# Set-up stretches of a residual stack of eight stages: loads merged and split over two queues, bias parts made by rows, statistics in halves

**Profile.** One profiled execution on the slowest core, in us unless ns is written; L12 is line 12 of the kernel. 1 busy time (PEld: TensorE's weight loads), 2 busy tenths in 40 slices (PEclk: granted clock), 3 DMA queues, 4 the chain that ended last, 5 costly groups with the idle time before them and its releaser, 6 DMA issues. The chain is left out here.

```text
span 7499.1 us, 189244 instructions
## 1 busy us (share of the span) xinstructions
PE 5942.4 (79%) x79720; PEld 4358.3 (58%) x79720; DVE 4808.3 (64%) x16917; ACT 2869.8 (38%) x4943; POOL 1029.7 (14%) x924
## 2 busy tenths in 40 slices
PE   4454568898878788888799688888888888888887
PEld 3343446666656577777577456556555565565565
DVE  6777964544558766666544586576675765775864
ACT  2221224444434311111112255456455554554553
POOL 1113522212210200000000110110111111011101
PEclk7667778998989755555699898999999989999988
DMA  1000000000000000000000000000000000000000
GB/s 34 1 0 3 1 30 1 1 1 1 1 5 2 6 3 3 3 3 4 24 1 1 19 2 2 11 2 2 11 2 7 6 2 7 6 2 11 2 2 15
DMA packets 61233, 44.78 MB, mean 6 GB/s; under 512 B 22521, under 2 KB 56125, under 8 KB 60227
## 3 DMA queue, kind: packets, MB, share of 16 engines
q1 hardware_dynamic: 60355, 32.26, 1.6%
HBM read 30.14 MB, written 2.10 MB: 4 GB/s over the span
## 5 line engine op out<-in xcount | busy, mean ns | idle before, releaser
L261 DVE TENSOR_REDUCE peak<-ps 128x8 f32<-128x1024 f32 (+1 forms) x832 | 817.0, 1024 | 261.2 <-PE ps L183 260.4
L303 ACT ACTIVATE e<-ps,H_lowT_c 77x1024 f32<-77x1024 f32 x384 | 405.2, 1104 | 266.4 <-PE ps L207 266.4
L303 ACT ACTIVATE e<-ps,H_lowT_s 128x1024 f32<-128x1024 f32 x384 | 406.7, 1110 | 249.0 <-PE ps L207 249.0
L221 PEld LDWEIGHTS ps<-e,H_vt 128*32 128x32 f32 (+1 forms) x12288 | 323.8, 113 | 259.1 <-ACT e L303 143.2
L221 PE MATMUL ps<-e,H_vt 128*32 128x128 f32 (+1 forms) x12288 | 438.9, 284 | 23.6 <-DVE xs L281 17.7
L2483 POOL TENSOR_TENSOR H_rstd<-H_veps,neghalf 128x4 f32<-128x4 f32 (+1 forms) x146 | 160.8, 1101 | 2123.9 <-DVE H_veps L2479 2123.9
L207 PE MATMUL ps<-H_qr,H_km 32*128 32x128 f32 (+1 forms) x12288 | 430.1, 279 | 0.0
L207 PEld LDWEIGHTS ps<-H_qr,H_km 32*128 32x128 f32 (+1 forms) x12288 | 415.7, 172 | 16.1 <-issue 3.0
L311 ACT ACTIVATE oT<-ps 128x512 f32<-128x512 f32 x416 | 248.4, 597 | 360.3 <-PE ps L221 360.3
L2181 ACT ACTIVATE F_rz<-F_gsum 128x32 f32<-128x32 f32 x256 | 58.6, 229 | 822.8 <-DVE F_gsum L2119 822.8
L183 PE MATMUL ps<-H_km,H_qr 32*128 32x512 f32 (+1 forms) x3072 | 350.8, 524 | 0.0
(11 more groups left out here) (650 smaller groups left out, 13804.4 us busy)
## 6 DMA issues: line engine op xcount, KB each, us to landing
G_w<-in_L_ffn_w SPq DMA_DIRECT2D x16, 256.0 KB
H_f<-in_L_xcond_f_w SPq DMA_DIRECT2D x12, 256.0 KB
H_nw<-in_L_xcond_n_w SPq DMA_DIRECT2D x21, 128.0 KB, 2.1
A_cond<-in_cond SPq DMA_DIRECT2D x1, 2048.0 KB
out_x<-x_all SPq DMA_DIRECT2D x1, 2048.0 KB, 8.7
ctx_rows<-in_ctx SPq DMA_DIRECT2D x1, 1232.0 KB
D_wq<-in_L_xcond_attn_wq SPq DMA_DIRECT2D x2, 512.0 KB
D_wk<-in_L_xcond_attn_wk SPq DMA_DIRECT2D x2, 512.0 KB
```

What stands on the lines that cost most here:

```text
L221: last = nc.tensor.matmul(ps[PAD_COLS * s:PAD_COLS * (s + 1), FLAT, r * S:(r + 1) * S], vt_of(u)[0:keys, QUAD * r + s, :], e[0:keys, half, ...
L261: last = nc.vector.tensor_reduce(peak[:, HL * half:HL * (half + 1)], view, AX.X, ALU.max, negate=True)
L303: nc.scalar.activation(e[0:keys, half, :], ps[0:keys, AGAIN[half]:AGAIN[half] + 2, :].rearrange("p b t -> p (b t)"), ACT.Exp, bias=low(u) ...
```

**Starting point.**

| what | value |
|---|---|
| time, median of 3 runs | 7483.62 us (7473.76 to 7487.52) |
| time of the profiled execution | 7501.0 us |
| its span | 7499.1 us |
| granted TensorE clock, mean over the span | 0.838 of full speed |
| TensorE (matmul) busy | 5942.4 us, 79% |
| VectorE busy | 4808.3 us, 64% |
| ScalarE busy | 2869.8 us, 38% |
| GpSimd busy | 1029.7 us, 14% |
| DMA, all queues | 44.78 MB, mean 6 GB/s |
| busiest slice for DMA (the first of 40) | 34 GB/s |
| TensorE clock by slice | between 5 and 9 tenths |

**Task.**

```python
x = x + _L0_xcond_ref(cond_1024, ctx_1024, _layernorm(x), ...)   # slot attention, 3 iterations
x = x + _L0_ffn_ref(_layernorm(x), ...)                          # product-key experts
x = x + _L1_xcond_ref(_layernorm(x), cond_1024, ctx_1024, ...)   # block: two attentions, gated feed-forward
x = x + _L1_ffn_ref(_layernorm(x), ...)                          # attention and 8 experts
x = x + _L2_xcond_ref(_layernorm(x), ctx_1024, cond_1024, ...)   # GRU over 128 steps with attention
x = x + _L2_ffn_ref(_layernorm(x), ...)                          # 8 experts, the best 2 per token
x = x + _L3_xcond_ref(_layernorm(x), cond_1024, ctx_1024, masks, ...)  # 6 layers
x = x + _L3_ffn_ref(_layernorm(x), ...)                          # ternary weights
```

**Patch.** Five set-up stretches and one helper are altered:

- Start: the first stretch (ident, ctx, x, own_row, condT) and that of the slot stage become one; the slot stage's loads are issued by ScalarE's queue. VectorE waits for the two small bias loads alone before it makes the bias parts.
- `bias_rows`: all three rows of the tile do the same subtraction with a factor of their own (`taken`, 0 or -1 for each row), so that row 0 keeps the first part, row 1 the second and row 2 the rest: six steps in place of nine (eight without a copy of the source).
- Block stage: bias rows and the small loads of the norms on ScalarE's queue; the bias parts are made before the wait for GpSimd's power.
- Attention and experts: the fill of `vt` goes from VectorE to GpSimd.
- Experts: w2 and the bias rows on ScalarE's queue, w1 and b1 on SyncE's; the bias parts wait for the bias rows alone.
- Layers: the first layer's weights are loaded in the stretch of the tables and masks (that stretch and the next become one); the statistics go in two halves of 16 tiles; the fill of `vt` goes to GpSimd.

```diff
         def bias_rows(step, wide, src):
             n = wide.shape[1]
...
+            left, part, at = bias_raw[:, 0:n], bias_part[:, 0, 0:n], wide[0:3, :]
             step(nc.vector.memset(wide, 0.0))
-            if src is not None:
-                step(nc.vector.tensor_copy(raw, src))
-            step(nc.vector.tensor_copy(hi, raw))
-            step(nc.vector.tensor_tensor(raw, raw, hi, ALU.subtract))
-            step(nc.vector.tensor_copy(mid, raw))
-            step(nc.vector.tensor_tensor(raw, raw, mid, ALU.subtract))
-            step(nc.vector.tensor_scalar(at, hi, ident[0:3, 0:1], None, ALU.mult))
-            step(nc.vector.scalar_tensor_tensor(out=at, in0=mid, scalar=ident[0:3, 1:2], in1=at, op0=ALU.mult, op1=ALU.add))
-            step(nc.vector.scalar_tensor_tensor(out=at, in0=raw, scalar=ident[0:3, 2:3], in1=at, op0=ALU.mult, op1=ALU.add))
+            step(nc.vector.tensor_copy(part, src))
+            step(nc.vector.scalar_tensor_tensor(out=left, in0=part, scalar=taken[:, 0:1], in1=src, op0=ALU.mult, op1=ALU.add))
+            step(nc.vector.tensor_copy(part, left))
+            step(nc.vector.scalar_tensor_tensor(out=left, in0=part, scalar=taken[:, 1:2], in1=left, op0=ALU.mult, op1=ALU.add))
+            step(nc.vector.tensor_copy(at, left))
...
# start and slot stage, one stretch
+                        sp.dma_start(ident[:], dram["ident"]).then_inc(sem["loaded"], 16)
+                        sp.dma_start(ctx_tm, dram["ctx_1024"].rearrange("b t d -> t b d")).then_inc(sem["loaded"], 16)
+                        sp.dma_start(x_all[:], dram["x"].rearrange("b t d -> t b d")).then_inc(sem["loaded_q"], 16)
+                        sp.dma_start(own_row[:], dram["own_row"]).then_inc(sem["loaded_q"], 16)
+                        sp.dma_start(condT[:], dram["condT"]).then_inc(sem["loaded_q"], 16)
...
+                    @block.scalar
+                    def _(act):
+                        act.dma_start(bu_raw[:], dram["L0_xcond_bu"].partition_broadcast(3)).then_inc(sem["small_loaded"], 16)
+                        act.dma_start(b2_raw[:], dram["L0_xcond_b2"].partition_broadcast(3)).then_inc(sem["small_loaded"], 16)
...
+                        for n in names:
+                            act.dma_start(w[n][:], dram["L0_xcond_" + n]).then_inc(sem["small_q"], 16)
+                        act.dma_start(cond_bc[:], dram["cond_1024"].rearrange("b d -> (b d)").partition_broadcast(128)).then_inc(sem["small_q"], 16)
+                        for n in cols:
+                            act.dma_start(col[n][:], dram["L0_xcond_" + n].unsqueeze(1)).then_inc(sem["small_q"], 16)
+                        act.wait_ge(sem["small_q"], 16 * (n_loads - 2))
                         nc.scalar.activation(row["q_logsig"][:], row["q_logsig"][:], ACT.Exp)
...
# block stage
+                        dve.wait_ge(sem["small_loaded"], 16 * len(rows_first))
+                        for a in (1, 2):
+                            bias_rows(step, wa[a, "bo"][:], wa[a, "bo_raw"][:])
+                        bias_rows(step, b2[:], b2_raw[:])
                         dve.wait_ge(sem["rstd_ready"], 1)
...
# attention and experts
-                        step(nc.vector.memset(vt[:], 0.0))
-                        nc.vector.memset(vt[:, :, :, :, HD:HP], 1.0)
...
+                        step = Steps(pool, sem["pool_step"])
+                        step(nc.gpsimd.memset(vt[:], 0.0))
+                        nc.gpsimd.memset(vt[:, :, :, :, HD:HP], 1.0)
                         pool.wait_ge(sem["var_ready"], 1)
...
# experts
+                        sp.dma_start(wg[:], dram["L2_ffn_gate_w"]).then_inc(sem["loaded"], 16)
+                        for x in range(EXPERTS):
+                            sp.dma_start(w1[:, x, :], dram["L2_ffn_w1"][x]).then_inc(sem["loaded"], 16)
...
+                        for x in range(EXPERTS):
+                            act.dma_start(w2[:, x], dram["L2_ffn_w2"][x].rearrange("(c p) n -> p c n", p=D), allow_slow_non_contiguous=True).then_inc(sem["small_q"], 16)
+                        act.wait_ge(sem["small_q"], 16 * EXPERTS)
...
-                        dve.wait_ge(sem["loaded"], 16 * len(loads))
+                        dve.wait_ge(sem["small_loaded"], 16 * len(rows_first))
                         bias_rows(step, bg[:], bg_raw[:])
                         bias_rows(step, b2[:], b2_raw[:])
...
# layers
+                    PARTS = [slice(0, B // 2), slice(B // 2, B)]
...
+                        loads = first_loads(0)
+                        for dst, src in loads:
+                            sp.dma_start(dst, src, allow_slow_non_contiguous=True).then_inc(sem["small_q"], 16)
+                        sp.wait_ge(sem["small_q"], 16 * len(loads))
...
+                        for part in PARTS:
+                            step(row_statistics(lambda u: x_all[:, u, :], range(part.start, part.stop)))
+                            row_moments(step, part)
+                        for i, part in enumerate(PARTS):
+                            dve.wait_ge(sem["rstd_ready"], i + 1)
+                            for u in range(part.start, part.stop):
+                                last = normalised(y_all[:, u, :], x_all[:, u, :], u)
+                            step(last)
+                            step(row_statistics(lambda u: y_all[:, u, :], range(part.start, part.stop)))
+                            row_moments(step, part)
...
+                        step = Steps(pool, sem["pool_step"])
+                        step(nc.gpsimd.memset(vt[:], 0.0))
+                        nc.gpsimd.memset(vt[:, :, :, :, HD:HP], 1.0)
+                        for r in range(4):
+                            row_deviations(pool, r, PARTS[r % 2])
```

More of the change, by code:

```diff
@@ L51 @@
     "gates_summed", "h_high", "h_middle", "h_low", "c_high", "c_middle", "c_low", "w_high", "w_low", "den_done", "later_ready",
-    "limits_found", "limits_turned", "limits_folded", "limits_spread", "scales_ready", "reset_done", "kept",
+    "small_loaded", "small_q", "limits_found", "limits_turned", "limits_folded", "limits_spread", "scales_ready", "reset_done", "kept",
 ]
@@ L112, in build @@
         bias_raw = sb("bias_raw", [3, EXPERTS * D])
-        bias_part = sb("bias_part", [3, 2, EXPERTS * D], BF16)
+        bias_part = sb("bias_part", [3, 1, EXPERTS * D], BF16)
+        taken = sb("taken", [3, 2])
         ps = ctx.enter_context(nc.psum_tensor("ps", [128, 8, 512], F32))
@@ L324, in small_scalar, with bias_rows @@
                 meanwhile(units, 0)
-        def bias_rows(step, wide, src=None):
+        def bias_rows(step, wide, src):
             n = wide.shape[1]
-            raw, hi, mid, at = bias_raw[:, 0:n], bias_part[:, 0, 0:n], bias_part[:, 1, 0:n], wide[0:3, :]
+            left, part, at = bias_raw[:, 0:n], bias_part[:, 0, 0:n], wide[0:3, :]
             step(nc.vector.memset(wide, 0.0))
-            if src is not None:
-                step(nc.vector.tensor_copy(raw, src))
-            step(nc.vector.tensor_copy(hi, raw))
-            step(nc.vector.tensor_tensor(raw, raw, hi, ALU.subtract))
-            step(nc.vector.tensor_copy(mid, raw))
-            step(nc.vector.tensor_tensor(raw, raw, mid, ALU.subtract))
-            step(nc.vector.tensor_scalar(at, hi, ident[0:3, 0:1], None, ALU.mult))
-            step(nc.vector.scalar_tensor_tensor(out=at, in0=mid, scalar=ident[0:3, 1:2], in1=at, op0=ALU.mult, op1=ALU.add))
-            step(nc.vector.scalar_tensor_tensor(out=at, in0=raw, scalar=ident[0:3, 2:3], in1=at, op0=ALU.mult, op1=ALU.add))
+            step(nc.vector.tensor_copy(part, src))
[3 more added lines that the diff above has]
+            step(nc.vector.tensor_copy(at, left))
         def lay_bias(out, wide):
@@ L354, in split @@
             return nc.vector.tensor_tensor(part(2), rest_, part(1), ALU.subtract)
[L356 to L392, removed]
         gram = sb("gram", [D, D + 1])
@@ L434, in _ @@
                     def _(sp):
[L435 to L438, removed]
+                        sp.dma_start(ident[:], dram["ident"]).then_inc(sem["loaded"], 16)
[3 more added lines that the diff above has]
+                        sp.dma_start(condT[:], dram["condT"]).then_inc(sem["loaded_q"], 16)
+                        sp.wait_ge(sem["loaded_q"], 16 * 3)
+                        sp.wait_ge(sem["small_q"], 16 * (n_loads - 2))
+                    @block.scalar
+                    def _(act):
+                        act.dma_start(bu_raw[:], dram["L0_xcond_bu"].partition_broadcast(3)).then_inc(sem["small_loaded"], 16)
+                        act.dma_start(b2_raw[:], dram["L0_xcond_b2"].partition_broadcast(3)).then_inc(sem["small_loaded"], 16)
                         for n in wide:
@@ L441, in _ @@
                             src = src.rearrange("a b d -> (a b d)") if n.startswith("q_") else src
[L442 to L450, removed]
+                            act.dma_start(row[n][:], src.partition_broadcast(128)).then_inc(sem["small_q"], 16)
```

(130 more changed lines are left out.)

**Effect.** The edit saved 0.95% of the run time.

The changed kernel takes 7411.93 us (median of 5 runs, 7400.15 to 7416.22) against 7483.62 us: 71.7 us less, ratio 0.9905 with an interval of 0.9891 to 0.9919 (about 61 to 82 us).

The account below looks back on a forecast made before the run. The prediction took the barrier-closed set-up stretches, ended by the last load or VectorE step, as what the change shortens. Its terms, 16 + 3 + 7.5 + 8 + 13 + 13 + 2 = 62.5 us less, gave 7421 us, range 7400 to 7446.

Parts of the forecast that it names:

- comes off the total almost in full: Set-up stretches, each closed by a barrier with TensorE idle: what is cut there shortens the total, as nothing parallel hides it.
- The start: Start: merged loads land at about 25 us, statistics begin near 27 us in place of 43.09 us: about 16 us less.
- The block stage: Block stage: three bias chains move into VectorE's wait for GpSimd's power: about 7.5 us less.
- attention and experts: Attention and experts set-up: a fill goes from VectorE to GpSimd, three chains lose about 4 us: 8 us less.
- The product keys: Product keys set-up: two bias chains go from nine steps to six and lose a third of their work: about 3 us.
- The experts: Experts set-up: bias chains run during the weight load and two queues spare some issue time: about 13 us less.
- The layers' set-up: Before the layers: the weight load overlaps and halves hide most of VectorE's first wait: about 13 us less.
- The doubt that GpSimd's fill might hold up the first power: Layers' set-up: GpSimd's fill may delay its first power; no size of its own, within the about 13 us.
- the six bias chains inside the layers: Inside the six layers: the six bias chains give perhaps 2 us.
- a way to a slower end: A later slice's granted TensorE clock falls from 9 to 5 tenths, costing 120 us: about 7541 us; chance of slower 0.02.

**Why the prediction was right, and where it was not.**

**The cause.** The time fell by 71.7 us because the six set-up stretches, in which TensorE is busy for 16.5 of 233.7 us and a barrier waits for the slowest engine, became 62.6 us shorter by the traces (233.7 to 171.1 us). All of the change but the bias chain inside the layers (the VectorE steps that make the three bfloat16 parts of a layer's bias) brought 59.4 us in the time (7427.6 against 7487.0 us; 50 to 77 us by the interval), so this part comes off the total almost in full, as predicted. A second, smaller cause was missed: the shorter bias chain inside the layers, alone, made the kernel before 25.0 us faster (7462.0 against 7487.0 us; 15 to 35 us by the interval).

**The start, 16 us predicted, 15.0 us measured.** Two stretches became one, so that all loads run together and the bias parts are made meanwhile. The last load released ScalarE at 26.5 us, estimated at 25. All bytes still had to come, and the small work hid beneath.

**The block stage, 7.5 predicted and 7.7 measured; attention and experts, 8 and 9.0.** In the block stage the bias chains were to move into VectorE's wait for GpSimd's power; in the other the fill of `vt` was to go to GpSimd, and the chains were to get shorter. Three bias chains fitted into the 5.4 us that GpSimd's power takes, since the new helper had also made them shorter, 5.1 us in all. The fill on GpSimd took 3.51 us beside VectorE's statistics and slowed neither. The Trainium skill, "SBUF — State Buffer", Who interferes with whom, states that a VectorE instruction with at most one input from SBUF and outside its two-port modes does not contend with GpSimd; the trace agrees: the statistics of 16 tiles took 3.19 us beside the fill in the layers' set-up and 3.18 us behind it.

**The product keys, 3 predicted, 4.2 measured.** Only the two bias chains are shorter here. They gave 3.0 us (8.65 to 5.64 us), as predicted. The rest lies ahead of them: TensorE's first matmul, which waits for the last small load, came 7.36 us behind the first load before and 5.86 us after. Why is open.

**The experts, 13 predicted, 11.4 measured.** The bias chains were to run during the load, and a second queue was to spare issue time. The bias chain left the path, but the two queues bought little. In the kernel before, from the first load to VectorE's release by the weights:

```profile
3658.37:3677.50 19.13, 0.00 (x0) 0.00 (x0) 1.41 (x10) 0.00 (x0) 1.03 (x1) 0.59 0.89 221
```

In the changed kernel, from the first load to the end of the last transfer, just ahead of the barrier:

```profile
3618.54:3636.60 18.06, 0.00 (x0) 0.00 (x0) 7.45 (x22) 0.00 (x0) 1.03 (x1) 0.59 0.94 234
```

The DMA engines were busy 0.89 of 19.13 us at 221 GB/s, and then 0.94 of 18.06 us at 234 GB/s. So the weights bound this stretch, 9 us beyond the chains. The Trainium skill, "DMA: Bandwidth & Descriptors", Issuing engines are not separate DMA queues, says that transfers started by several engines run on the same 16 DMA engines and that only issue time is saved; the trace agrees, with about 1 us gained.

**The layers' set-up, 13 predicted, 15.3 measured.** The first weights were to load beside the tables, the statistics to go in halves, and GpSimd to fill `vt`. The doubt that GpSimd's fill might hold up the first power was not borne out: the fill was through when the variances of the first half came, and GpSimd still idled 0.83 us for them.

**The term that was far too small: the six bias chains inside the layers, priced at 2 us.** The prediction gave this price without a working; it is a third of a microsecond per layer. The chain stands between two attentions where TensorE waits for VectorE. Its direct price is one microsecond in each layer (3.94 to 2.97 us), so 6 us. The rest is what follows: TensorE idles behind the chain (3.11 us before, 2.14 us after), the granted clock falls to 0.50, and TensorE, busy 29.27 of 30 us, works on at 1.2 GHz, in some layers for over 40 us. Over eight traces, four with each chain, the drop behind the old chain lasted 41 to 44 us in ten of 24 layers, the one behind the short chain 34 us in five of 24, and never longer; in all other layers it lasted 10 to 14 us. With the old chain the six layers took 3146, 3164, 3154 and 3116 us, with the short one 3127, 3108, 3116 and 3108 us. That the long drops got shorter stands in every one of these traces that has any; that they also got rarer is likely and not shown. The prediction named the clock only as a way to a slower end.

**What stays open.** 59.4 and 25.0 us make 84.4 us, 12.7 us more than the medians show for the whole change. The intervals of the parts (50 to 77 and 15 to 35 us) leave room for that, and the first layer may count in both: it took 526.8 and 526.7 us in the two traces with the old set-up and the old chain, and 512.6 to 516.5 us in the six with either or both of them new, so that either part alone brings these 10 to 14 us and the two together bring them once. On one trace of most kernels this is argued, not shown. A kernel with all of the change, its set-up filled up again to 236.8 us, took 7449.6 us, 33.5 us under the kernel before: 8.5 us beyond the 25.0 us of the chain, though the two intervals (29 to 65 and 15 to 35 us) overlap. In its trace the stage with the GRU steps, which the change does not touch, was shorter too:

```profile
2487.94:3643.94 1156.00, 954.52 (x25219) 815.50 (x25219) 791.37 (x5023) 218.46 (x800) 47.57 (x34) 0.51 0.02 4
```

It took 1156.0 us against 1162.7 to 1166.4 us in the seven other traces; why is open. Seen from the changed kernel, the 65.7 us of set-up put back (171.1 to 236.8 us) cost only 37.7 us in the time. By the traces the layers (3108.5 against 3126.9 us) and this stage (1156.0 against 1163.2 us) were 25.6 us shorter there, nearly the difference; on one trace of each this too is argued. One trace of the kernel before with only the layers' set-up changed had no long drop in spite of the old chain, in the shortest of executions that ran from 7437.8 to 7515.2 us. Why one drop ends after some 14 us and the next after 34 to 44 us was not found. The total was forecast well, 7421 against 7411.9 us, and that is in part luck: the set-up was forecast at 60.5 us and gave 62.6 us, but had the 25.0 us of the chain come in full on top of the other part, the time would have been 7399 us, just under the range (7400 to 7446 us).

**What to carry to other kernels.**

Stretches closed by a barrier can be priced one by one from the order of time: what is cut from the engine or load that ends last comes off nearly whole, until the next one ends last (here the weights, 9 us later). A microsecond of another engine at a point where TensorE waits for it can be worth more than a microsecond (here about 4 us in each layer, 25.0 us in six): look at the granted clock in the tens of microseconds behind it, and take such small work out of these gaps first. Where the repeated layers of one trace differ by 10 us and more, compare kernels by several executions and by the sum of the stretches that the change touched.

**What the runs showed of the hardware that was not expected.**

A granted clock that has fallen can stay at 0.50 for tens of microseconds while TensorE is busy 29.27 of 30 us. Set-up stretches, bound by loads and VectorE, repeated within 0.4 us in sum between two executions of one program (233.7 and 233.3 us), while its six layers differed by 17.7 us (3146.4 and 3164.1 us). And some VectorE work goes with a slower GpSimd: a power over 128x16 elements took 2.90 to 2.93 us three times and 6.39 us beside VectorE's conversion of the masks from bytes to bfloat16. In the kernel before, a power over 128x32 elements took 5.43 us, and 8.92 us beside the same conversion.
